# Cross-attention by pairs of steps, with the context queries between the two items' values

## The edit

Odd steps no longer exist: each even step of every engine handles two items. TensorE's order in a pair is: both scores, turn of the first item of the pair before, query chunk 2, chunks 0 and 1, turn of the second, (in step 2 the output product,) values of the first, the `SM` product, values of the second. The two score areas lie in banks 2, 3 and 4, 5, the turned weights in bank 7 alone, and the two context areas in the unused columns of banks 2 and 3; so the scores also wait for the context copies of the pair before. VectorE takes both maxima first and copies both contexts between its rotary chunks 0 and 1 (in step 2 after chunk 1), and the whole LayerNorm of the tile before now runs in one piece at the end of step 2. ScalarE normalizes the weights of a pair at the pair's end. GpSimd's work is the same, but for the columns of its two additions.

```diff
-        def SC(t, p):
-            late = is_tile(t, NT - 1) or is_tile(t, NT - 2)
-            return ps[:, 0:2, 0:L] if late and p % 2 else ps[:, 2:4, 0:L]
-        TR = ps[:, 4:6, 0:LC * P]
+        def SC(p):
+            return ps[:, 4:6, 0:L] if p % 2 else ps[:, 2:4, 0:L]
+        TR = ps[:, 7, :].rearrange("p (e k) -> p e k", e=2)
         LK = ps[:, 6, :]
         LKT = ps[:, 1, 0:64]
-        AX_ = ps[:, 7, 256:256 + 32]
+        AX_ = ps[:, 3, 260 + P:260 + P + 32]
         QT = ps[:, 6, 0:FT]
         OPX = ps[:, 6, FT:FT + D]
-        CX = ps[:, 7, 0:P]
+        CX = [ps[:, 2 + i, 260:260 + P] for i in range(2)]
         def LNT(bank):
             return ps[:, bank, 256:512].rearrange("p (k t) -> p k t", k=KD)
...
@@ step of ScalarE (act) @@
+                if p % 2:
+                    return
+                norm_due = has_a and isinstance(t, int) and (p == 2 and t > 1 or is_tile(t, NT - 1) and p == 4)
+                norm_out = has_a and isinstance(t, int) and (p == 4 and t > 1 or is_tile(t, NT - 1) and p == 6)
+                def scores_out(k):
+                    act.wait_ge(mx_ready, n + k + 1)
+                    at_least(act, tr_done, n + k - 1)
+                    at_least(act, aw_ready, n + k - 1)
                     for e in range(2):
...
+                        nc.scalar.activation(at[:, k, e], SC(k)[:, e], ACT.Exp, bias=nmax[:, k, e:e + 1],
+                                             accum_out=rsum[:, k, e:e + 1]).then_inc(exp_done, 1)
+                def turned(k):
+                    act.wait_ge(tr_done, n + k - 1)
+                    at_least(act, av_done, n + k - 3)
+                    nc.scalar.copy(aT[:, k], TR).then_inc(tr_evac, 1)
+                def normed_weights(k):
+                    act.wait_ge(ri_ready, n + k + 1)
+                    for e in range(2):
+                        last = nc.scalar.mul(at[:, k, e, 0:LC * P], at[:, k, e, 0:LC * P], rinv[:, k, e:e + 1])
                     last.then_inc(normed, 1)
+                def queries_out():
+                    if (has_q or is_tile(t, NT - 2) and p == 0) and not (is_tile(t, -2) and p == 0):
+                        act.wait_ge(qt_done, 4 * t + p // 2 + 8)
+                        nc.scalar.copy(q_part(p + 1, tp), QT.rearrange("p (b s) -> p b s", b=2 * BT)).then_inc(q_ready, 1)
+                pair_before = (p and has_a) or (not p and has_prev)
+                if pair_before:
+                    turned(0)
                 if has_a:
...
+                    scores_out(0)
+                if norm_out:
+                    k = t - 1 if p == 6 else t - 2
+                    lnT_out(NT + k + 1, k, 6)
+                if pair_before:
+                    turned(1)
+                if has_a:
+                    scores_out(1)
+                if p != 2 or not has_a:
+                    queries_out()
+                if has_a:
+                    normed_weights(0)
+                    normed_weights(1)
+                if norm_due:
+                    k = t - 1 if p == 4 else t - 2
+                    act.wait_ge(lnT_done, NT + k)
+                    wait_alone(act, ln_bias, k + 1, act_tick)
+                    nc.scalar.activation(hn[:, 0], xres[:, k], ACT.Identity, bias=nbias, scale=rstd[:, 0]).then_inc(hn_ready, 1)
+                if p == 2 and has_a:
+                    queries_out()
+                if isinstance(t, int) and t < 0 and p % 4 == 2:
...
@@ step of TensorE (pe) @@
+                if p % 2:
+                    return
+                pair_before = (p and has_a) or (not p and has_prev)
+                norm_out = has_a and isinstance(t, int) and (p == 4 and t > 1 or is_tile(t, NT - 1) and p == 6)
+                def turn(k):
+                    pe.wait_ge(normed, n + k - 1)
+                    at_least(pe, tr_evac, n + k - 2)
                     for e in range(2):
...
+                        for c in range(LC):
+                            last = nc.tensor.transpose(TR[:, e, c * P:(c + 1) * P], at[:, k, e, c * P:(c + 1) * P], ident)
+                    last.then_inc(tr_done, 1)
+                def queries(chunks):
                     j = 4 * (tp % 2) + p // 2
...
                     x = hU[1 - tp // 2]
...
+                    for c in chunks:
                         cols = slice(c * P, (c + 1) * P)
                         last = product(QB(c),
                                        [(A[0][:, kc, j, cols], A[1][:, kc, j, cols]) for kc in range(KD)],
                                        [(x[:, 0, kc], x[:, 1, kc]) for kc in range(KD)])
...
                     last.then_inc(qb_done, 1)
+                def values(k):
+                    slot, half = x_item((p + k + 6) % 8)
+                    pe.wait_ge(tr_evac, n + k - 1)
+                    if has_a:
+                        pe.wait_ge(exp_done, 2 * n + k + 1)
+                    at_least(pe, cx_evac, n + k - 3)
+                    if half == 0:
+                        pe.wait_ge(kv_roped, 4 * t + slot + 1)
+                    if p == 0 and k:
+                        pe.wait_ge(ax_ready, t)
+                        own = slice(64 * (1 - tp % 2), 64 * (1 - tp % 2) + 64)
+                        nc.tensor.matmul(AX_[own], ax.rearrange("p a g -> p (a g)"), SAME, start=True, stop=True)
+                    for c in range(LC):
+                        for e in range(2):
+                            last = nc.tensor.matmul(CX[k][64 * e:64 * e + 64, :], kvn[:, slot, c],
+                                                    aT[:, k, e, c * P:(c + 1) * P],
+                                                    start=c == 0, stop=c == LC - 1)
+                    last.then_inc(av_done, 1)
+                if has_a:
+                    b, half = x_item(p)
+                    if tp % 2 == 0:
+                        pe.wait_ge(q_ready, 4 * t + 4 * half + 4)
+                    at_least(pe, exp_done, 2 * n - 2)
+                    at_least(pe, cx_evac, n - 2)
+                    if p == 2 and has_prev:
+                        pe.wait_ge(ae_ready, t)
+                    for k in range(2):
+                        if half == 0:
+                            pe.wait_ge(kz_roped, 4 * t + b + k + 1)
+                        if k:
+                            at_least(pe, exp_done, 2 * n)
+                        for e in range(2):
+                            rows = slice(64 * e, 64 * e + 64)
+                            last = nc.tensor.matmul(SC(k)[:, e], xq[rows, tp // 2, half, 4 * (tp % 2) + b + k],
+                                                    KT[rows, b + k], start=True, stop=True)
+                        last.then_inc(sc_done, 1)
+                if pair_before:
+                    turn(0)
+                if norm_out:
+                    pe.wait_ge(q_ready, min(64, 4 * t + p // 2 + 7))
+                    ln_transposes(NT + (t if p == 6 else t - 1), 0, 6)
+                if has_q:
+                    at_least(pe, rope_mul, n + 15)
+                    if isinstance(t, int) and t < 0:
+                        j = 4 * (tp % 2) + p // 2
+                        pe.wait_ge(fold_evac, 4 * j + 4)
+                        pe.wait_ge(fold_lo, 2 * j + 2)
+                        pe.wait_ge(x_lo, 1)
+                    elif tp % 2 == 0 and p == 0:
+                        pe.wait_ge(x_lo, d + 2)
+                    queries((2,))
+                    at_least(pe, rope_mul, n + 16)
+                    queries((0, 1))
+                if pair_before:
+                    turn(1)
                 if p == 2 and has_prev:
                     pe.wait_ge(cx_evac, 8 * t)
...
+                    if t > 2:
+                        pe.wait_ge(lnT_evac, t + NT - 2)
                     pe.wait_ge(q_ready, 4 * t + 8 if not isinstance(t, int) else min(64, 4 * t + 8))
                     for pr in range(XP):
                         nc.tensor.matmul(OPX, ctxT[:, pr], W2[:, pr], start=pr == 0, stop=False)
...
                     pe.wait_ge(ld_g[1 - tp % 2], 16 * ((t + 1) // 2))
                     own = slice(64 * (1 - tp % 2), 64 * (1 - tp % 2) + 64)
                     nc.tensor.matmul(OPX, ae[own], gl[own], start=False, stop=True).then_inc(op_done, 1)
...
+                if pair_before:
+                    values(0)
+                if (has_q or is_tile(t, NT - 2) and p == 0) and not (is_tile(t, -2) and p == 0):
                     if isinstance(t, int) and (t < 0 or t == 0 and p == 0) and p % 4 == 0:
                         pe.wait_ge(g_evac, 2 * t + 4 + p // 4)
...
                     at_least(pe, q_ready, 4 * t + p // 2 + 7)
                     if p == 2 and has_prev:
                         pe.wait_ge(op_evac, t)
+                    if norm_out:
+                        pe.wait_ge(lnT_evac, NT + t - 1)
                     for c, e in ((0, 0), (1, 1), (2, 0), (2, 1)):
                         last = nc.tensor.matmul(QT[64 * e:64 * e + 64], SM[:, j, c, 64 * e:64 * e + 64],
```

(202 more changed lines are left out.)

9 lines of the change are left out of this document (1 added, 8 removed).

## The program it belongs to

```python
x: (64, 32, 256)   ctx_512: (64, 257, 64)   # 64 batches, 2048 rows of x
def _L0_xattn_ref(hidden_q, kv_c, ...):      # 16 heads, 257 keys
    q_big = rope(einsum(hidden_q @ Wq.T, w_kc_q))        # 192 wide
    q_r = einsum('bshq,hqr->bhsr', q_big, W_qr)          # 64 wide
    k_r = einsum('bld,hdr->bhlr', kv_r, W_kr)            # kv_r = rope(kv_c)
    scores = einsum('bhsr,bhlr->bhsl', q_r, k_r)
    ctx_c = einsum('bhsl,bld->bhsd', softmax(scores), kv_r)
    return einsum('bhsd,hkd->bhsk', ctx_c, w_kc_kv) @ Wo.T
x = x + _L0_xattn_ref(_layernorm(x), ctx_512, ...)
x = x + _L0_attn_ref(_layernorm(x), ...)    # causal self-attention
x = x + _L0_ffn_ref(_layernorm(x), ...)     # gated feed-forward
```

## The kernel as it stood

| | before |
|---|---|
| time, median of 3 runs | 1104.18 us (1100.92 to 1105.55) |
| the profiled execution's own time | 1104.1 us |
| its span | 1102.2 us |
| TensorE busy | 1050.2 us (95%) |
| TensorE weight loads busy | 862.4 us (78%) |
| VectorE busy | 844.7 us (77%) |
| ScalarE busy | 605.5 us (55%) |
| GpSimd busy | 601.8 us (55%) |
| from 400 to 500 us: TensorE, VectorE, ScalarE, GpSimd | 100.00, 81.01, 66.65, 69.66 us; granted clock 1.00 |

### One profiled run, no edit

How to read it: one execution, slowest core, us unless ns; L and a number is a source line. 1 busy time by engine, 2 the same in 40 slices (tenths; PEclk the granted TensorE clock), 3 DMA queues, 4 the chain that set the end, 5 groups by cost and what they waited for, 6 DMA issues and landing times. The chain is left out here.

```text
span 1102.2 us, 26745 instructions
## 1 busy us (share of the span) xinstructions
PE 1050.2 (95%) x9513; PEld 862.4 (78%) x9513; DVE 844.7 (77%) x2160; ACT 605.5 (55%) x1621; POOL 601.8 (55%) x857
## 2 busy tenths in 40 slices
PE   6889999999999999999887799999999999899998
PEld 5766777777777777777655589888888888899998
DVE  5666779777777887777754888888888899567674
ACT  2335667666666676666765455655656656422221
POOL 0227686666667766666772755655556556322221
PEclk7999999999999999999989999999999999999999
DMA  9312221121212121121420300000000000000000
GB/s 337 140 48 69 59 59 46 47 61 47 55 53 61 45 57 52 46 61 47 138 74 17 138 1 2 1 2 2 1 2 1 2 2 2 1 11 20 10 19 21
DMA packets 28513, 51.19 MB, mean 46 GB/s; under 512 B 3433, under 2 KB 17385, under 8 KB 26729
## 3 DMA queue, kind: packets, MB, share of 16 engines
q1 hardware_dynamic: 28392, 49.61, 14.3%
HBM read 46.45 MB, written 3.15 MB: 45 GB/s over the span
## 5 line engine op out<-in xcount | busy, mean ns | idle before, releaser
L971 PE MATMUL ps<-rounded 128*128 128x256 f32 x1376 | 415.6, 302 | 8.5 <-DVE words L1443 4.9
L973 PE MATMUL ps<-rounded 128*128 128x256 f32 x1376 | 392.1, 285 | 0.0
L972 PE MATMUL ps<-rounded 128*128 128x256 f32 x1376 | 391.9, 285 | 0.0
L971 PEld LDWEIGHTS ps<-rounded 128*128 128x128 f32 x1376 | 260.8, 190 | 64.0 <-issue 48.8
L973 PEld LDWEIGHTS ps<-rounded 128*128 128x128 f32 x1376 | 261.7, 190 | 1.4
L972 PEld LDWEIGHTS ps<-rounded 128*128 128x128 f32 x1376 | 261.6, 190 | 1.3
L622 POOL TENSOR_TENSOR words<-words 128x256 f32<-128x256 f32 (+1 forms) x128 | 128.5, 1004 | 184.1 <-DVE words L1443 183.7
L801 ACT ACTIVATE words<-ps,words 128x257 f32<-128x257 f32 x256 | 119.5, 473 | 79.8 <-DVE words L1421 78.6
L793 ACT ACTIVATE words<-words 128x256 f32<-128x256 f32 x256 | 116.9, 509 | 0.0
L1421 DVE TENSOR_REDUCE words<-ps 128x2 f32<-128x514 f32 x128 | 87.8, 686 | 32.2 <-PE ps L1003 30.4
L807 ACT COPY words<-ps 128x512 f32<-128x512 f32 x128 | 75.0, 586 | 65.0 <-PE ps L1048 64.5
(11 more groups left out here) (123 smaller groups left out, 1876.0 us busy)
## 6 DMA issues: line engine op xcount, KB each, us to landing
words<-in_kvT SPq DMA_DIRECT2D x64, 257.0 KB, 2.6
words<-in_pairs SPq DMA_DIRECT2D x8, 1024.0 KB, 6.4
words<-in_kvn SPq DMA_DIRECT2D x64, 128.0 KB, 2.4
words<-in_x SPq DMA_DIRECT2D x2, 1024.0 KB, 9.6
words<-in_qS SPq DMA_DIRECT2D x1, 2048.0 KB, 8.0
words<-in_gu SPq DMA_DIRECT2D x2, 1024.0 KB, 8.8
words<-in_oS SPq DMA_DIRECT2D x1, 2048.0 KB, 7.6
out<-words SPq DMA_DIRECT2D x8, 256.0 KB, 2.1
```

The lines of the kernel that those rows point to most:

```text
L971: nc.tensor.matmul(o, wh, xh, start=first and j == 0, stop=False)
L972: nc.tensor.matmul(o, wh, xl, start=False, stop=False)
L973: ins = nc.tensor.matmul(o, wl, xh, start=False, stop=last and j == n - 1)
```

## Timing with the edit

New time over old: 1.0156, so slower.

The changed kernel takes 1120.36 us (median of 4 runs, 1119.96 to 1121.28) against 1103.31 us before: ratio 1.0156, 95% interval 1.0139 to 1.0173, slower by 17 us. Its profiled execution has a span of 1118.2 us, 16.0 us longer. After the cross-attention nothing moved: the first scores of the self-attention start 16.4 us later (623.7 us against 607.3) and the span ends 16.0 us later.

What follows compares the result with a forecast made beforehand. TensorE was taken as the bound; +9 to +20 us from pairs and +6 to +12 from the LayerNorm, together +15 to +32, of which 21 was taken, gave 1125 us, range 1103 to 1147.

Steps and rivals of the forecast that it cites:

- both added waits: Scores waiting for the second context's copy, some 0.55 us a pair, and maxima delayed by the LayerNorm, 0.5 to 0.9 us a tile.
- LayerNorm in one piece: After step 2 it holds VectorE about 3 us; 0.5 to 0.9 us a tile reach TensorE, +6 to +12 us.
- first term: Pairs of steps: gain set against the copy's round trip, net +0.15 to +0.35 us; +9 to +20 us over 56 pairs.
- TensorE sets the pace where the change acts: From 400 to 500 us TensorE is always busy at clock 1.00; its work stays the same, so only gaps can change.
- The round trip of the context's copy: Next pair's first scores wait for the copy of the second context, which follows TensorE's last values: some 0.55 us a pair.
- The gain of 0.2 to 0.4 us a pair: In each pair, a removed wait of scores for exponentials and one gap fewer between score groups save 0.2 to 0.4 us.
- one merged junction of 0.2 us: Two score groups of 0.64 us, each with a gap behind it, keep only one gap, saving about 0.2 us a pair.
- a wait of the scores for the exponentials: Scores' gap of 0.38 us, where about 0.17 is usual, is taken away, saving 0.2 us a pair.
- The last two tiles stay near even: The last two tiles, which have no queries, were expected to take about the same time as before.

## Afterwards

### Why the prediction was right, and by which terms it was wrong

The prediction was 1125 us (1103 to 1147), slower with a chance of 0.70; measured were 1120.36. The direction, the engine that sets the pace and both added waits held. The terms did not have the sizes given: the gain per pair was too small, the cost of the LayerNorm in one piece too small as well, and these errors cancelled in part. That the total came within 5 us is therefore partly luck: by its first term an ordinary pair should have been slower, and it was slightly faster.

**Main cause.** Cross-attention by pairs of steps shortens TensorE's own sequence, but the changed kernel puts two waits of VectorE into it. First, the contexts share banks with the scores, and since the context queries stand between the values of the two items, the second values are TensorE's last work of a pair and nothing covers the copy of their context: the next scores start 1.05 us after the values, where 0.54 us is enough. Second, the LayerNorm stands in one piece of 4.1 us ahead of the maxima of step 4. With both taken away (second context in another bank, LayerNorm in parts) the kernel took 1091.85 us, 28.5 us less than changed and 12 less than before. With the context queries behind both values (ScalarE's copy of them one place later, all else as changed) it took 1099.85 us, 20.5 us less and 4 us less than before: the order in the title is by itself the difference between slower and slightly faster than before. With only the second context moved to another bank it took 1109.35 us, with only the LayerNorm in parts 1111.74 us. No run has the LayerNorm in parts and the context queries last.

**TensorE sets the pace where the change acts: right.** It had no idle time from 400 to 500 us before and has 10.9 us after, with the same matmuls at the same granted clock of 1.00. All of the loss is there: the stages behind the cross-attention shifted as a block.

**The round trip of the context's copy, said to be 0.55 us a pair: right.** Measured 1.05 - 0.54 = 0.51 us; with the second context in another bank the pair of steps 6 and 7 (pair 6, 7; in the changed kernel it has neither the output product nor the LayerNorm) went from 6.71 to 6.13 us.

**The gain of 0.2 to 0.4 us a pair, from one wait and one gap fewer: too small, the step that failed.** The same groups of one pair, start to start, by the two timelines (the pairs at 402.13 and 437.46 us):

| us | scores | queries | turns | values | context queries | pair |
|---|---|---|---|---|---|---|
| before | 1.28 | 2.37 | 1.04 | 1.13 | 1.01 | 6.83 |
| changed | 1.07 | 2.22 | 0.94 | 1.54 | 0.86 | 6.63 |

The second values hold the 0.51 us of round trip; all else is 0.71 us shorter. So an ordinary pair did not get 0.15 to 0.35 us slower, as predicted, but 0.12 us faster on the mean of pair 6, 7 (6.71). The prediction counted one merged junction of 0.2 us, and another 0.2 us that it took for a wait of the scores for the exponentials: 0.38 us of idle loads after the context queries. That was no wait: in the kernel with the context queries last, scores follow them after the same 0.39 us, when the exponentials are long done. TensorE's weight loads show more of them (200 to 500 us, the kernel before, then the changed one; count | busy us, mean ns | idle before):

```profile
L971 PEld LDWEIGHTS ps<-rounded 128*128 128x128 f32 x228 | 42.8, 188 | 25.3 <-issue 22.3 <-DVE words L1443 3.0
...
L1066 PEld LDWEIGHTS ps<-words 128*64 128x64 f32 x602 | 32.5, 136 | 11.0 <-issue 11.0
```

```profile
L991 PEld LDWEIGHTS ps<-rounded 128*128 128x128 f32 x218 | 41.2, 189 | 0.0
...
L1020 PEld LDWEIGHTS ps<-words 128*128 128x128 f32 x291 | 32.1, 140 | 12.0 <-issue 12.0
```

The queries lost 25.3 us of idle time before their loads, as they no longer follow scores; 12.0 us came back before the turns, which follow the scores now, once a pair and no longer twice. The idle stands where the shape of the array's tile changes: scores have 64 rows by 128 columns, turns and queries 128 by 128, values and context queries 128 by 64. A pair had six such changes before (idle loads of 0.33 us twice, 0.17 three times and 0.39 once) and has three now (0.33, 0.17 and, where no copy is waited for, 0.17). The size goes with the matmuls ahead of the change: 0.17 us behind those of 128 columns, 0.33 to 0.39 us behind those of 256 or 257. Idle loading is not the same as lost time of TensorE: per pair it fell by 0.89 us, the pair without its round trip by 0.71. The Trainium skill, "TensorEngine Tiling (Array Packing)", section "Key Properties", has it that changing the tiling mode, and not just the tile, drains TensorE. The trace agrees: between values and context queries, both 128 by 64, the two pairs above show no such gap.

**LayerNorm in one piece, said to hold VectorE for 3 us and to cost 0.5 to 0.9 us a tile: too small.** The piece took 4.1 us, since its small steps, each waiting for the one before, start 0.29 to 0.43 us apart for 0.14 to 0.27 us of work each; before, they ran between other operations. The pair of steps 4 and 5, right behind it, grew by 1.50 us (6.83 to 8.33). The LayerNorm's transposes moved there too, and they stayed when the parts were spread: with the LayerNorm in parts alone the pair took 7.24 us, with the second context in another bank as well 6.32. By whole tiles, the parts are worth 0.44 us while the copy's wait stands and 1.53 us once it is gone.

**"The last two tiles stay near even": wrong.** The last three tiles cost 4.3 us. In the last two, which make no queries, the pair of steps 4 and 5 grew from 5.07 to 10.12 and 10.27 us, and shorter pairs gave part of it back. In both VectorE does two parts of the next stage's weights and then the LayerNorm, and only then the maxima of step 4, while TensorE has no queries to go on with. The last tile:

```profile
590.99 2.35 DVE L1409 TENSOR_TENSOR rounded<-words,rounded 128x1024 fp32r<-128x1024 f32 x2
593.25 0.42 DVE L1341 BATCH_NORM_STATS2 words<-words 128x6 f32<-128x256 f32 x1
...
597.30 1.28 DVE L1420 TENSOR_REDUCE words<-ps 128x2 f32<-128x514 f32 x2
```

```profile
598.68 2.28 PE L1049 MATMUL ps<-words 128*64 128x128 f32 x16 [4.38 <-issue]
```

For the last tile this was read from the trace alone. For the last but one, where TensorE waits 4.23 us in the same place, a run shows it: with the LayerNorm in parts there that pair took 6.77 us, with the last tile's left at 10.28, and the last three tiles took 89.1 us, against 93.8 changed and 89.5 before. Part of these differences is the clock: in the changed kernel TensorE was busy for 1.64 us between 560 and 565 us, and from 565 to 575 us its granted clock was 0.50 (1.2 GHz), while in the kernel before only 565 to 570 us had 0.50 throughout. How the 4.3 us divide between the wait and the clock is open.

A gain that the prediction had not, 3.2 us in the stretch to the first output product (126.85 to 123.67), stays open and need not come from the change. TensorE's granted clock was lower in that stretch before (0.75 from 85 to 90 us, against 1.00). The kernel with the LayerNorm in parts, whose instructions are those of the changed kernel up to there, took 126.54 us for it, with a granted clock of 0.71 from 90 to 95 us where the changed one had 1.00.

**The sum.** Predicted were +9 to +20 us from the pairs and +6 to +12 from the LayerNorm, +15 to +32 together, of which the forecast took 21. Measured over 12 tiles: the pair of steps 4 and 5 +18.0 us, that of steps 2 and 3 +1.0, the other two together -3.7, and outside the 12 tiles -3.2 at the start and +4.3 at the end. The terms also don't add up as the prediction had them: the two edits alone took off 11.0 and 8.6 us, together 28.5, since either wait takes up what the other sets free.

### What to carry to other kernels

Before an engine's order is changed, look at its last work ahead of each wait: if what it waits for is the emptying of that very work, the whole round trip lies open (0.51 us a pair here), and independent work moved behind it, here 0.86 us of context queries, covers it. That has its own price: the second values then followed the first at once and waited for the copy of their turned weights, and where the copy's wait was gone anyway the same move made an ordinary pair 0.31 us longer (6.13 to 6.44). Group TensorE's work by the shape of its tiles (each change here goes with 0.17 to 0.39 us of idle weight loading), but don't let a long chain of small dependent operations stand in one piece ahead of a result that the bound engine needs. Where two waits lie on the same loop, take both away before judging either.

### What the runs showed of the hardware

Two score groups on the same two 64-row halves run in 1.07 us together against 1.28 in two places, and a change of the tile's shape goes with idle weight loading: 0.17 us behind matmuls of 128 columns (128 by 128 to 128 by 64, 128 by 64 to 64 by 128), 0.33 us behind those of 257 (64 by 128 to 128 by 128) and 0.39 us behind those of 256 (128 by 64 to 64 by 128). A chain of one-column VectorE operations, each waiting for the one before, starts one every 0.29 to 0.43 us, though each is busy for only 0.14 to 0.27 us; the one operation in it that waits for nothing starts 0.07 us after the one ahead (430.08 and 430.15 us).
